# Rows placed ahead of the keys, constants between third-layer steps, splits behind the value evictions, and MLP products begun inside the last heads

**Trace summary.** One profiled execution on the slowest core, in us unless ns is written; L12 is line 12 of the kernel. 1 busy time (PEld: TensorE's weight loads), 2 busy tenths in 40 slices (PEclk: granted clock), 3 DMA queues, 4 the chain that ended last, 5 costly groups with the idle time before them and its releaser, 6 DMA issues.

```text
span 407.4 us, 5439 instructions; the slowest of 8 cores (400.0 to 407.4 us)
## 1 busy us (share of the span) xinstructions
PE 301.8 (74%) x1758; PEld 256.3 (63%) x1758; DVE 295.3 (72%) x653; ACT 221.4 (54%) x400; POOL 139.3 (34%) x302
## 2 busy tenths in 40 slices
PE   3500004589999888597968688975689989999996
PEld 1200004448887777476757566964579989999995
DVE  0799999738689999578844789565488865866654
ACT  2689996452746654464667255471057856455420
POOL 4377771432501354124212512566015021323300
PEclk9955555669999999899998699998589998999999
DMA  6799500171499999749975644369402076461001
GB/s 142 260 347 270 194 1 0 58 230 49 180 246 325 314 294 327 248 130 300 318 246 172 177 129 182 80 142 191 84 22 47 2 227 239 162 244 62 0 2 51
DMA packets 18796, 68.17 MB, mean 167 GB/s; under 512 B 3930, under 2 KB 4762, under 8 KB 15130
## 3 DMA queue, kind: packets, MB, share of 16 engines
q1 hardware_dynamic: 16224, 51.41, 41.3%
q0 software_dynamic: 2352, 15.37, 12.2%
q10 hardware_dynamic: 192, 1.05, 1.3%
HBM read 52.32 MB, written 10.75 MB: 155 GB/s over the span
## 4 chain that ended last, share of the span: by engine, by line
PE 51%; DVE 20%; DMA 15%; issue 5%; ACT 5%; POOL 2%; SPq 0%; ACTq 0%; POOLq 0%; DVEq 0%
PE bank L644 17%; DVE gr_junk L565 8%; PE bank L674 8%; DMA outputs_by_expert<-bl_out 4%; PE bank L965 3%; PE bank L2090 3%; PE bank L1969 3%; DMA at_w<-in_query_rows 3%; DMA unit_raw<-in_moe_w,ro_weights_at 3%; DMA at_raw<-in_WkT 3%; PE bank L1012 2%; DVE unit_lo L281 2%; PE bank L2048 2%; DMA at_raw<-in_Wv 2%; PE bank L442 2%
## 5 line engine op out<-in xcount | busy, mean ns | idle before, releaser
L281 DVE TENSOR_TENSOR unit_lo<-unit_raw,unit_hi 128x1024 fp32r<-128x1024 f32 x65 | 91.1, 1439 | 9.9 <-ACT unit_hi L272 4.8
L272 ACT ACTIVATE unit_hi<-unit_raw 128x1024 fp32r<-128x1024 f32 x50 | 50.1, 1055 | 6.1 <-DMA unit_raw<-in_moe_w,ro_weights_at 6.1
L281 POOL TENSOR_TENSOR unit_lo<-unit_raw,unit_hi 128x1024 fp32r<-128x1024 f32 x10 | 25.0, 2503 | 59.8 <-ACT unit_hi L272 59.7
L451 PE MATMUL bank<-ident,gr_sim 128*128 128x128 f32 x32 | 6.6, 400 | 50.2 <-DVE gr_sim L587 50.2
L451 PEld LDWEIGHTS bank<-ident,gr_sim 128*128 128x128 f32 x32 | 6.4, 312 | 51.0 <-issue 51.0
L478 ACT ACTIVATE gr_junk<-gr_sim,gr_mid 128x512 bf16<-128x512 f32 x48 | 34.6, 723 | 3.9 <-POOL gr_mid L520 0.9
L644 PE MATMUL bank<-ml_xT_hi,unit_hi 128*128 128x256 f32 x128 | 36.5, 285 | 0.0
L644 PE MATMUL bank<-ml_xT_hi,unit_lo 128*128 128x256 f32 x128 | 36.2, 283 | 0.0
L644 PE MATMUL bank<-ml_xT_lo,unit_hi 128*128 128x256 f32 x128 | 36.2, 283 | 0.0
L1031 POOL CAST unit_hi<-unit_raw 128x1024 fp32r<-128x1024 f32 x13 | 15.8, 1218 | 58.8 <-PE bank L1012 36.6
L1012 PE MATMUL bank<-unit_hi,bl_hT_hi 128*128 128x512 f32 x30 | 14.3, 478 | 17.4 <-DVE bl_hT_lo L999 17.4
(11 more groups left out here) (348 smaller groups left out, 961.3 us busy)
## 6 DMA issues: line engine op xcount, KB each, us to landing
unit_raw<-in_moe_w SPq DMA_DIRECT2D x10, 1536.0 KB, 12.6
unit_raw<-in_mlp_w SPq DMA_DIRECT2D x8, 1536.0 KB, 8.2
rows_by_expert<-bl_kept SPq DMA_DIRECT2D x1, 3840.0 KB, 28.9
bl_kept<-rows_by_expert SPq DMA_DIRECT2D x15, 256.0 KB, 8.2
outputs_by_expert<-bl_out SPq DMA_DIRECT2D x15, 256.0 KB, 5.5
at_K<-h_hi SPq DMA_DIRECT2D x8, 256.0 KB, 9.5
x<-in_x SPq DMA_DIRECT2D x4, 256.0 KB, 5.4
at_raw<-in_WqT SPq DMA_DIRECT2D x1, 1024.0 KB, 12.7
```

What stands on the lines that cost most here:

```text
L272: act.activation(g["w_hi"][buffer_of(u)][:, part], raw[:, part], ACT.Copy).then_inc(ready, 1)
L281: return eng.tensor_tensor(g["w_lo"][buffer_of(u)][:, part], g["raw"][raw_of(u)][:, part], g["w_hi"][buffer_of(u)][:, part].bitcast(F32), ...
L451: last = pe.matmul(bank[:, t, q * P:(q + 1) * P], S[:, q, t * P:(t + 1) * P], ident[:], start=True, stop=True)
```

**Old kernel.**

| what | value |
|---|---|
| time, median of 3 runs | 411.58 us (409.77 to 411.79) |
| the profiled execution | 409.13 us; span of its slowest core, core 4: 407.4 us |
| spans of the other cores | 400.0 to 404.7 us |
| PE busy | 301.8 us (74%) |
| DVE busy | 295.3 us (72%) |
| ACT busy | 221.4 us (54%) |
| POOL busy | 139.3 us (34%) |
| chain that ended last, share of the span | PE 51%, DVE 20%, DMA 15%, issue 5%, ACT 5%, POOL 2% |
| in it: DMA of query_rows | 3% |
| placements of the keys' hi parts | 8 DMAs of 256 KB, median 9.5 us from issue to landing |

**Computes.**

```python
x = residual                                   # after the third layer
attn = attention(rmsnorm(x, ln1_w))            # 16 heads, causal, 512 tokens
mod = 0.1 * tanh(attn @ A)                     # rank 16
h = rmsnorm(x, ln2_w)
gate = silu(h @ W_in.T + mod * (h @ A) @ B)
out = residual + (gate * (h @ W_up.T)) @ W_down.T   # 2048 hidden
```

**Change tried.** On GpSimd the constants of the last layer (masks, selectors) are written between two steps of the third layer, and the value stack is cleared there too; the DMAs of the query and key rows are started before the lower parts of the value weights and of the MLP's first gate weights. On ScalarE the placements of the keys' rests are asked for in two halves and the split of the MLP's first unit stands behind the value evictions. On VectorE the rests of that unit's up and down weights stand behind the maxima of heads 1 and 2. TensorE begins the up product of MLP unit 0 at step 27 of the heads, and the first two units are interleaved with the steps of the modulation. The gate rest of unit 1 moves from GpSimd to VectorE, ahead of the modulation's rows; two copies and one more on the way of the modulation are dropped. 

```diff
@@ third layer, gpsimd
         root(0)
         root(1)
+        g["at_constants"](pool, step)
         norm(0)
         norm(1)
         root(2)
         root(3)
+        g["at_clear"](pool, step)
         norm(2)
         norm(3)
@@ attention, gpsimd
     def gpsimd(pool):
         step = linked(pool, g["pool_chain"])
-        clear_values(pool, step)
-        pool.wait_ge(ml["a_h"], 1)
-        pool.tensor_tensor(ml["A_split"][:, :, 1, :], att.A[:], ml["A_split"][:, :, 0, :].bitcast(F32), ALU.subtract)\
-            .then_inc(ml["a_l"], 1)
-        constants(pool)
-        att.value_weights_lo(pool)
-
-        pool.wait_ge(att.wqk_l, QK_PARTS)
-        pool.wait_ge(att.wu_p, 2)
-        pool.dma_start(K[KQ:KQ + SLOTS + 2].rearrange("p e n -> p (e n)"), i["key_rows"].bitcast(F32R)).then_inc(rows_in, 16)
-
-        pool.wait_ge(att.wu_l, 1)
-        gate_lo(pool, g, MLP_FIRST)
-        pool.wait_ge(q_p, GB)
-        pool.dma_start(Q[KQ:KQ + SLOTS].rearrange("p e n -> p (e n)"), i["query_rows"].bitcast(F32R)).then_inc(rows_in, 16)
...
         last.then_inc(ml["residual"], 1)
+        pool.wait_ge(q_p, GB)
+        pool.dma_start(Q[KQ:KQ + SLOTS].rearrange("p e n -> p (e n)"), i["query_rows"].bitcast(F32R)).then_inc(rows_in, 16)
+        pool.wait_ge(att.wqk_l, QK_PARTS)
+        pool.wait_ge(att.wu_p, 2)
+        pool.dma_start(K[KQ:KQ + SLOTS + 2].rearrange("p e n -> p (e n)"), i["key_rows"].bitcast(F32R)).then_inc(rows_in, 16)
+
+        att.value_weights_lo(pool)
+        pool.wait_ge(ml["a_h"], 1)
+        pool.tensor_tensor(ml["A_split"][:, :, 1, :], att.A[:], ml["A_split"][:, :, 0, :].bitcast(F32), ALU.subtract)\
+            .then_inc(ml["a_l"], 1)
+        gate_lo(pool, g, MLP_FIRST)
@@ attention, tensor, in the loop over the steps s of the heads
+            if s == UP_AHEAD:
+                pe.wait_ge(mx_r, SLOTS * HEADS)
+                g["ml_units"].up_ready(pe, 0, 0)
+                g["ml_units"].products(pe, 0, 0, 1, 0)
@@ attention, scalar
         for o in range(GB):
             keys_hi(1, o)
-        gate_up_hi(act, g, MLP_FIRST)
-        down_hi(act, g, MLP_FIRST)
+        act.wait_ge(k_l, 2 * GB)
+        for j in range(2):
+            place(act, K, 2, k_lo, j, k_in[j])
         act.wait_ge(ml["hat_p"], 1)
         act.activation(haT[:], bank[0:2 * RK, 5, 0:NO], ACT.Copy).then_inc(ml["hat_r"], 1)
-        act.wait_ge(k_l, 2 * GB)
-        for j in range(GH):
-            place(act, K, 2, k_lo, j, k_in[j])
         act.wait_ge(v_0, 1)
...
         for kt in range(3):
             values_hi(kt)
+        for j in range(2, GH):
+            place(act, K, 2, k_lo, j, k_in[j])
+        gate_up_hi(act, g, MLP_FIRST)
+        down_hi(act, g, MLP_FIRST)
@@ attention, vector
             keys_lo(1, o)
-        up_lo(dve, g, MLP_FIRST)
-        down_lo(dve, g, MLP_FIRST)
...
             if s < HEADS:
                 maximum(s)
+            if s == 1:
+                up_lo(dve, g, MLP_FIRST)
+            if s == 2:
+                down_lo(dve, g, MLP_FIRST)
@@ MLP
     def gpsimd(pool):
-        for u in range(1, MLP_UNITS):
+        for u in range(2, MLP_UNITS):
             gate_lo(pool, g, MLP_FIRST + u)
...
     def tensor(pe):
 
-        pe.wait_ge(g["at_max"], SLOTS * HEADS)
-        units.gate_up(pe, 0)
-        for u in range(MLP_UNITS):
+        units.u_ps.mark(units.products(pe, 0, 0, 1, 1))
+        units.gate_ready(pe, 0, 0)
+        units.products(pe, 0, 0, 0, 0)
+        turn_modulation(pe)
+        units.products(pe, 0, 0, 0, 1)
+        units.gate_ready(pe, 1, 1)
+        units.products(pe, 1, 1, 0, 0)
+        modulation_ready(pe)
+        units.modulate(pe, 0, 0)
+        units.products(pe, 1, 1, 0, 1)
+        units.modulate(pe, 1, 1)
+        units.up_group(pe, 1, 1)
+        units.down(pe, 0)
+        for u in range(1, MLP_UNITS):
...
     def vector(dve):
         step = linked(dve, g["vector_chain"])
 
+        gate_lo(dve, g, MLP_FIRST + 1)
         dve.wait_ge(th_r, 1)
-        step(dve.scalar_tensor_tensor(m_rows[:, :, 0, 0:RK], mod[:], MOD_SCALE, ml["ha"][:], ALU.mult, ALU.mult))
-        dve.tensor_copy(m_rows[:, :, 1, 0:RK], m_rows[:, :, 0, 0:RK])
-        dve.tensor_copy(m_rows[:, :, 2, 0:RK], m_rows[:, :, 0, 0:RK]).then_inc(m_r, 1)
+        for k in range(SLOTS):
+            last = dve.scalar_tensor_tensor(m_rows[:, k, :, 0:RK], mod[:, k].unsqueeze(1).broadcast_to([P, 3, RK]), MOD_SCALE,
+                                            ml["ha"][:, k].unsqueeze(1).broadcast_to([P, 3, RK]), ALU.mult, ALU.mult)
+        last.then_inc(m_r, 1)
         up_lo(dve, g, MLP_FIRST + 1)
         dve.wait_ge(mh_r, 1)
-        dve.tensor_copy(m_stack[0:64], m_hi[0:64].bitcast(F32))
-        dve.tensor_tensor(m_stack[64:96], bank[64:96, 6, 0:NO], m_hi[64:96].bitcast(F32), ALU.subtract)\
+        dve.tensor_tensor(m_stack[64:96], bank[64:96, 6, 0:NO], m_stack[64:96].bitcast(F32), ALU.subtract)\
            .then_inc(ms_r, 1)
```

More of the change, by code:

```diff
@@ L624, in __init__ @@
         self.acc_r = before.acc_r.after(per_tile) if before else Signal(sem(tag + "_y_added"))
-    def gate_up_group(self, pe, u, q, between=None):
[L628 to L656, removed]
@@ new lines, in products @@
+    def products(self, pe, u, q, which, k, chunks=range(DC)):
+        g, n, p = self.g, self.tokens, buffer_of(self.items[u])
+        more = self.mod is not None and which == 0
+        to = g["bank"][:, 2 * (q % 2) + which, k * n:(k + 1) * n]
+        for d in chunks:
+            at = (which * DC + d) * UH + (q % self.groups + k) * P
+            for m, (w, a) in enumerate(((g["w_hi"], self.xT_hi), (g["w_hi"], self.xT_lo), (g["w_lo"], self.xT_hi))):
+                last = pe.matmul(to, w[p][:, at:at + P], a[:, d, :], start=d + m == 0 and (k == 0 or not more),
+                                 stop=d == DC - 1 and m == 2 and not more)
+        return last
@@ new lines, in modulate, with gate_ready @@
+    def modulate(self, pe, u, q):
+        b_stack, m_stack = self.mod
+        n = self.tokens
+        for k in range(self.chunks):
+            at = u * UH + (q % self.groups + k) * P
+            last = pe.matmul(self.g["bank"][:, 2 * (q % 2), k * n:(k + 1) * n], b_stack[:, at:at + P], m_stack[:],
+                             start=False, stop=k == self.chunks - 1)
+        self.g_ps.mark(last)
+    def gate_ready(self, pe, u, q):
+        pe.wait_ge(self.g["gate_l"], self.items[u] + 1)
+        self.sil_r.wait(pe, q - 1)
@@ new lines, in up_ready, with up_group @@
+    def up_ready(self, pe, u, q):
+        pe.wait_ge(self.g["up_l"], self.items[u] + 1)
+        self.hid_r.wait(pe, q - 1)
+    def up_group(self, pe, u, q):
+        self.up_ready(pe, u, q)
+        for k in range(self.chunks):
+            last = self.products(pe, u, q, 1, k)
+        self.u_ps.mark(last)
+    def gate_up_group(self, pe, u, q, between=None):
+        self.gate_ready(pe, u, q)
+        for k in range(self.chunks):
+            last = self.products(pe, u, q, 0, k)
+        if self.mod is not None:
+            self.modulate(pe, u, q)
+        else:
+            self.g_ps.mark(last)
+        if between is not None:
+            between()
+        self.up_group(pe, u, q)
@@ L1735 @@
 FINISH = 9
+UP_AHEAD = HEADS + LAG + PRODUCT + 1
 def phase_attention(s_, sem, g, att):
@@ L1902, in clear_values, with constants @@
         last.then_inc(v_0, 1)
-    def constants(pool):
-        step = linked(pool, g["pool_chain"])
+    def constants(pool, step):
         step(pool.memset(sel[:], 0.0))
@@ L1923, in constants @@
         pool.tensor_copy(ident_r, ident[:]).then_inc(cst, 1)
+    g["at_clear"], g["at_constants"] = clear_values, constants
     def gpsimd(pool):
         step = linked(pool, g["pool_chain"])
-        clear_values(pool, step)
-        pool.wait_ge(ml["a_h"], 1)
-        pool.tensor_tensor(ml["A_split"][:, :, 1, :], att.A[:], ml["A_split"][:, :, 0, :].bitcast(F32), ALU.subtract)\
-            .then_inc(ml["a_l"], 1)
-        constants(pool)
-        att.value_weights_lo(pool)
-        pool.wait_ge(att.wqk_l, QK_PARTS)
-        pool.wait_ge(att.wu_p, 2)
-        pool.dma_start(K[KQ:KQ + SLOTS + 2].rearrange("p e n -> p (e n)"), i["key_rows"].bitcast(F32R)).then_inc(rows_in, 16)
-        pool.wait_ge(att.wu_l, 1)
-        gate_lo(pool, g, MLP_FIRST)
-        pool.wait_ge(q_p, GB)
-        pool.dma_start(Q[KQ:KQ + SLOTS].rearrange("p e n -> p (e n)"), i["query_rows"].bitcast(F32R)).then_inc(rows_in, 16)
         r_sc, r_bi = g["r_sc"], g["r_bi"]
@@ L2334, in phase_mlp @@
     m_rows = ml["m_rows"]
-    m_stack, m_hi = (g["over"]("ml_m_" + name, [96, NO], F32R, "xT_lo", k * NO) for k, name in enumerate(("stack", "hi")))
+    m_stack = g["over"]("ml_m_stack", [96, NO], F32R, "xT_lo")
     th_r, m_r, mt_p = sem("ml_tanh_ready"), sem("ml_m_ready"), sem("ml_mT_done")
@@ L2351, in phase_mlp @@
     units = Units(sem, "ml", g, range(MLP_FIRST, MLP_FIRST + MLP_UNITS), OWN, (ml["xT_hi"], ml["xT_lo"]),
```

(5 more changed lines are left out.)

**Forecast.** Before the heads the kernel was taken as bound by the query rows' DMA. 411.6 less 6 (rows, after losses in the heads), less 0.5 (end of heads), plus 0.3 (constants) gave about 405.5 us, range 402.5 to 409.5.

**Outcome.** Change in run time: -2.8%.

| | before | after |
|---|---|---|
| time, median of 4 runs | 411.0 us (409.8 to 411.8) | 400.2 us (397.7 to 400.4, and one of 426.8) |
| ratio | 1 | 0.972, 95% interval 0.966 to 0.977 |
| profiled execution; span of its slowest core | 409.1; 407.4 us | 397.7; 395.9 us |
| PE busy | 301.8 us (74%) | 302.5 us (76%) |
| chain: PE, DVE, DMA | 51%, 20%, 15% | 54%, 24%, 10% |

The run of 426.8 us had one die at a clock of 0.75 and is left out of the ratio. The kernel is faster by 2.8%, 11.7 us at the level of 411 us; PE does the same work (301.8 and 302.5 us busy), and most of what it lost is waiting.

The account below looks back on a forecast made before the run.

Parts of the forecast that it names:

- The rows: Ahead of the first score: issuing query and key rows some 10 us earlier gains 8 to 10 us.
- The constants: In the third layer: writing the last layer's constants there costs at most 1 us.
- 3 us of it delays the maxima: First heads: two VectorE weight rests, 5.8 us together at most, delay maxima and second stage by some 3 us.
- A gain of 0 to 1 us: End of heads: early up product fills the 0.73 us gap, but TensorE may wait for VectorE's gate rest instead.
- the slow 4.26 us for 24 matmuls: End of the heads: slow matmuls, part of whose time the early up product may spare.
- The other side of the forecast: First heads stall on later key groups and VectorE, taking 8 us back: 413 us; chance of slower 0.05.

**Why the prediction was wrong in size.**

The direction and the main mechanism held; the forecast of 405.5 us (402.5 to 409.5) missed 400.2 us, since one cost was forecast that did not come and one gain was put too small.

**The rows: right.** It said that the wait of 8.9 us ahead of the first score was the late DMA of the query rows, issued by GpSimd behind other work, and that asking for it early gains 8 to 10 us, the first group of keys ending the wait. The stretch from the first projection to the first score fell by 9.1 us, from 39.25 to 30.15 us, and the wait that is left, 2.2 to 4.4 us, is for the keys. This is the main cause of the measured outcome: with the two DMAs alone moved ahead in GpSimd's list, the stretch from the first projection to the end fell by 9.6 us of the 11.5 us that the whole change gives, 7.5 of them ahead of the first score and 2.0 in the first heads, which then ran at the full clock.

**The constants: needed only beside the rest.** It counted them as a cost of at most 1 us and gave them no gain. The cost was not seen on the slowest core: its first projection came at 250.0 us, as before (249.9 us). With the constants and the clearing alone moved, that stretch fell by 8.3 us in the median of the cores, though the time of the kernel by 0.7% only (0.2 to 1.3%). Either move takes GpSimd's list from in front of the query rows, and the gains do not add. But with both moved back in the changed kernel, behind the rows and the residual, 9.7 us were lost: 3.4 us ahead of the first score, where TensorE waited 5.6 us for the rest of `A` that GpSimd made last in that list, and some 3 us each in the first heads and in the second stage. The prediction looked at the list ahead of the DMA and not at what stood behind it.

**"3 us of it delays the maxima": the step that failed.** The prediction put two weight rests of 5.8 us together into the first heads beside VectorE's 5.4 us of 8; that is 3.2 us too much, and it wrote off 3 us. Measured: from the first score to the second stage 10.72 us before and 10.48 us after, no loss. The room was read rightly: 7.97 us of 10.72 were busy in the whole stretch, which leaves 2.75 us. What was wrong is the size of the rests. They take 1.69 and 1.21 us there on core 4 and 1.22 us each on the other seven cores, 2.4 to 2.9 us in place of 5.8, and with that the same sum gives no loss to speak of. The 5.8 us were measured where GpSimd ran its own rests at the same time. The page "GPSIMD Engine Reference" of the Trainium skill (Specifications) says that the two engines share their SBUF interface and contend when a VectorE instruction has two SBUF inputs; the trace agrees, 2.9 us beside GpSimd for 1.2 us alone. The profile page of the kernel before had a hint, since over the whole kernel the same group averages 1439 ns:

```profile
L281 DVE TENSOR_TENSOR unit_lo<-unit_raw,unit_hi 128x1024 fp32r<-128x1024 f32 x65 | 91.1, 1439 | 9.9 <-ACT unit_hi L272 4.8
```

With the splits of that unit put back in their old place, the second stage began 0.6 us sooner after the first projection, not 3 us; on the one core that had the same clock and nearly the same waits in both kernels, the stretch took 10.25 us without the rests and 10.49 us with them.

That room was there because TensorE went through these heads at the half clock. With the constants and the clearing put back behind the rows, the first heads began at the full clock, TensorE waited 2.7 us for maxima behind the rests, and they took 13.5 us. With only the first half of the up product put back, three of eight cores waited just 0.7 to 1.4 us ahead of the first score, began these heads at the full clock, and took 12.0 to 12.9 us. In the profiled execution of the changed kernel every core waited 2.2 us or more and fell to the half clock. So it is in part luck that no such stretch shows there: the forecast took the half clock as given, and its cost hung on it.

**"A gain of 0 to 1 us" at the end of the heads: too small.** Measured 2.1 us. With only the first half of the up product put back behind the heads, that part took 87.69 us, as the 87.78 us of before, for 85.68 us after. The prediction feared that TensorE would wait for the modulation's rows, because VectorE's gate rest stands ahead of them; in the trace the rows are ready at 327.86 us and the turn starts at 327.92 us, with at most 0.2 us between it and the matmuls before. And it read the slow 4.26 us for 24 matmuls, where 2.83 us is the same work later, but gave it almost no value. PE of the kernel before, 334 to 338 us:

```profile
334.00:338.00 4.00, 4.00 (x25) 4.00 (x24) 3.37 (x9) 0.23 (x1) 1.15 (x1) 0.62 1.04 316
```

and of the kernel after, 322 to 328 us:

```profile
322.00:328.00 6.00, 5.86 (x51) 5.65 (x50) 3.74 (x12) 2.24 (x4) 0.00 (x0) 1.00 0.99 328
```

The granted clock was 0.62, behind a pause of 0.73 us between two batches of small matmuls; with the pause filled it stays at 1.00 on all cores. So, against the changed kernel without it, the half product gave 0.6 us by its slot and about 1.5 us by the clock.

**The sum.** 9.1 and 2.1 us, and 0.2 us for the first heads, are the 11.5 us but for 0.1; the forecast was about 9, minus some 3, plus 0.5 and minus 0.3. The other side of the forecast, a stall on the later groups of keys, did not appear in the changed kernel; with the splits put back, five of eight cores waited 2.4 to 3.3 us for the row maxima, whose DMA SyncE issued behind the placements of the keys.

**What stays open.** Why 32 KB issued 2 us sooner, with only the constants moved, land in 4.1 to 7.7 us for 11 to 12 was not taken apart. The page "DMA: Bandwidth & Descriptors" of the Trainium skill (Issuing engines are not separate DMA queues) says that DMAs of all engines end up on the same 16 DMA engines and interleave; the landing of 3.6 us ahead of the placements and 11.7 us among them agrees. And in several experiments the second stage took 22 to 23 us for 19.7 us, with the half clock for 7 to 12 us of it. On most of these cores TensorE had waited ahead of it for VectorE or for the row maxima, but with the two DMAs alone moved one core shows it behind a wait of 0.6 us, as short as on cores that do not; which pause brings it on was not shown.

**What to carry to other kernels.**

A small DMA that many things wait for belongs ahead of the large ones that start soon after, and ahead of anything in its engine's list that it does not need; check then what this pushes back in the same list. Before a piece of work is written off as a cost, take its duration from a place where the other engine of its port is idle: here two rests were 2.4 us in place of 5.8. Compare the room at both clocks too, since room that the half clock leaves is gone when TensorE keeps the full one. Where the granted clock of PE is half, look for the pause ahead of it: filling a pause of 0.7 us was worth three times its length here, while on two cores filling a wait ahead of another wait only moved the half clock there.

**What the runs showed of the hardware.**

- A 32 KB DMA issued by GpSimd landed in 2.5 to 3.8 us ahead of the placements of the keys, in 4.1 to 7.7 us when issued some 2 us sooner than in the kernel before, and in 11.0 to 11.9 us in the kernel before.
- A VectorE subtraction of 128x1024 float32 took 1.2 us alone, 1.7 us with one of GpSimd beside it for 0.6 us of its time, 2.5 us with 1.4 us beside one, and 3.4 us with 2.3 us beside one: it grew by nearly as long as the two ran together.
- PE fell to the half clock behind a pause of 0.7 us between light batches on six of eight cores of the kernel before and on five of eight in the one with the up half put back, and kept the full clock behind the same pause on the others.
- With the splits put back, eight SyncE issues of 256 KB DMAs filled 13.9 us one after the other, and a small DMA behind them in the same list went out 1.9 us after its data was ready.
